# A banded-attention layer on eight cores: the weights' loads, roundings and low parts are spread over the first tiles

## The chip, the cores and the metric

The kernel runs on the 8 cores of one Trainium2 chip. Each core takes 4 of the 32 sequences and holds its own copy of all weights; the cores exchange nothing. The metric is the device time in microseconds of the slowest core. The kernel before takes 339.1 us, the median of 3 runs (338.41 to 339.25).

## What is computed

One pre-norm layer, in float32, on x of 32 x 512 x 256:

```python
x = x + attn(layernorm(x))   # q: 16 heads of 64, k and v: 4 heads; q and k rms-normed with weights;
                             # causal, window of 128 keys; softmax(q k / 8) v; then @ wo.T
h = layernorm(x)
gate = softmax(h @ gate_w.T)                     # 8 experts
t = einsum('nh,erh->ner', h, lora_U)             # rank 16
x = x + h @ weight.T + 1/16 * einsum('ne,eor,ner->no', gate, lora_V, t)
```

A product in float32 is made of three matmuls on rounded operands: each weight and each left operand is split into a high part (a copy by ACT, rounded) and a low part (plain minus high, by DVE), and TensorE adds high x high, high x low and low x high.

## The kernel before, in words

A core works on 16 tiles of 128 rows. The work of a tile is spread over about nine steps of a software pipeline: in step T each engine runs a fixed list of small functions for tiles T, T-1, T-2 and so on. The lists are written out by hand, one `step(T)` per engine (SP L227, POOL L317, ACT L461, DVE L708, TensorE L886). An engine executes its list strictly in order and each function first waits on the semaphores of its inputs, so an entry that waits holds up all entries behind it in its list. A function called for a tile outside 0 to 15 does nothing.

The path of one tile, by function: `load_x` (SP) - `x_statistics`, `x_mean_and_var`, `centre_x` (DVE) - `transpose_x` (TensorE) - `high_x` (ACT) - `low_x` (DVE) - `project_q(T, 0)`, `project_q(T, 1)`, `project_kv` (TensorE) - squares and copies (ACT), sums (DVE), `k_power`, `q_power`, `norm_q` (POOL) - transposes, `store_kT`, `store_qT` - `scores` in four groups - `mask_and_max` (DVE), `exps` (ACT), `inverse` (DVE), `norm_probs`, `norm_tails` (POOL) - transposes - `attend` - `high_y`, `low_y`, `project_out` - the second layernorm, the feed-forward product, the gate, `add_lora`, `add_x1`, `store`.

The weights come as seven parts, numbered as in `WEIGHTS` (L170): 0 and 1 are the two halves (by contraction chunk) of the first 512 query columns (256 KB each), 2 is keys and values (512 KB), 3 the second 512 query columns (512 KB), 4 the feed-forward weights (392 KB), 5 the output projection (1024 KB), 6 lora_V (128 KB). `load_weight(n)` (L208) brings part n into its place in the tile `w_plain`, `high_weights(n)` (L340) makes the high part, `low_weights(n)` (L499), `low_o_weights` (L503, part 5 in two halves) and `low_lora_weights` (L508, part 6) make the low part. In the kernel before all of this stands in `if T == 0` at the head of the lists of SP, ACT and DVE, before the first entry of any tile; on DVE the constant masks (`set_masks`) and the product of the norm weights stand there as well. The order of the loads is 2, norm weights, 5, 0, 4, 6, 3, 1, then x of tile 0. ACT rounds 6, 4, 1, 0, 2, 5, 3; DVE makes the low parts of 5a, 3, 0, 6, 4, 1, 2, 5b.

The tile `w_plain` is used a second time, for the transposed probabilities and the tails, so for tiles 0 and 1 `norm_tails` (POOL), `store_probs` and `store_tails` (ACT, DVE) also wait until the low parts of the weights that lay there are made (`weights_split`, L180). TensorE's matmuls with a weight wait for its low part in tile 0 only (for instance L780).

## Time and profile before

| | |
|---|---|
| median of 3 runs | 339.1 us |
| profiled execution, its own time | 339.4 us |
| its span on the slowest core (core 4) | 337.5 us; the other cores 334.7 to 337.4 us |
| busy in the span | PE 290.0 us (86%), ACT 236.0 (70%), DVE 215.2 (64%), POOL 210.7 (62%) |
| granted TensorE clock, mean | 0.987 |
| first matmul | at 31.25 us |
| chain that ended last | PE 77%, DVE 7%, issue 5%, ACT 3%, DMA 3% |
| DMA queue of SP | 11.03 MB in 11520 packets |

The span runs from the first to the last instruction of a core; the time of the profiled execution holds 1.9 us more than the span. Rows that begin with a number give start, duration, engine (SPq is SP's issue of a transfer, PEld TensorE's weight load), line and operation, then the tile written and the tile read; in brackets stands how long the engine was idle ahead of it and what ended that. A matmul's start is more reliable than its end.

### The profile page before, as it was taken

To read this page: it belongs to the slowest core of one execution; us is meant where nothing else is said; L and a number is where in the kernel's file an instruction comes from. 1 tells how busy PE (TensorE), PEld (TensorE's weight loads), DVE (VectorE), ACT (ScalarE), POOL (GpSimd) and SP (SyncE) were. 2 spreads that over 40 slices of the span, in tenths; PEclk is the share of its full clock that TensorE was granted. 3 is DMA by queue.
4 is the path that set the end of the run, shared out by engine and by line. 5 is a ranking of instruction groups with operands and counts; after the bars stand their busy time and mean duration, and the time that the engine had idled before them with its cause. 6 is when DMAs were issued, how large, how long until landed. Compare 5 with 4: busy or idle time off the path is not lost.

```text
span 337.5 us, 9128 instructions; the slowest of 8 cores (334.7 to 337.5 us)
## 1 busy us (share of the span) xinstructions
PE 290.0 (86%) x2848; PEld 254.1 (75%) x2848; DVE 215.2 (64%) x1026; ACT 236.0 (70%) x824; POOL 210.7 (62%) x253
## 2 busy tenths in 40 slices
PE   0001989999999999999999999999999999898863
PEld 0001767778889889898989898989898989798742
DVE  0047366594848586877767695959584948585552
ACT  1150489987887787887878787878877787885210
POOL 4000479979596849596867676767686777825000
PEclk9999999999999999999999999999999999999995
DMA  7800011101000101011010102020101010101000
GB/s 191 247 13 0 1 49 48 49 2 34 2 2 1 48 19 45 20 34 34 20 30 20 47 2 64 2 63 3 34 2 47 3 51 0 50 2 34 16 17 32
DMA packets 11568, 11.62 MB, mean 34 GB/s; under 512 B 1664, under 2 KB 10752, under 8 KB 11520
## 3 DMA queue, kind: packets, MB, share of 16 engines
q1 hardware_dynamic: 11520, 11.03, 11.4%
q8 instruction: 24, 0.39, 0.5%
q14 instruction: 24, 0.20, 0.2%
HBM read 5.25 MB, written 2.10 MB: 22 GB/s over the span
## 4 chain that ended last, share of the span: by engine, by line
PE 77%; DVE 7%; issue 5%; ACT 3%; DMA 3%; POOL 2%; SPq 2%; DVEq 0%; ACTq 0%; POOLq 0%
PE ps L763 14%; PE ps L765 12%; PE ps L764 12%; PE ps L808 9%; PE ps L841 9%; PE ps L817 8%; PE ps L769 7%; DMA w_plain<-w_qkv 3%; PE ps L849 3%; PE ps L826 2%; SPq L209 2%; DVE soft L590 1%; DVE yT_l L621 1%; DVE wqkv_l L501 1%; POOL q_r L264 1%
## 5 line engine op out<-in xcount | busy, mean ns | idle before, releaser
L413 ACT ACTIVATE soft<-soft,neg_max 128x160 f32<-128x160 f32 (+4 forms) x256 | 102.0, 408 | 12.4 <-DVE neg_max L590 12.4
L295 POOL TENSOR_TENSOR soft<-soft,rden 128x512 f32<-128x512 f32 x64 | 66.7, 1045 | 30.6 <-DVE rden L597 30.1
L264 POOL TENSOR_TENSOR q_r<-q_ms,minus_half 128x8 f32<-128x8 f32 x32 | 53.0, 1656 | 35.8 <-DVE q_ms L573 35.8
L590 DVE CUSTOM_DVE_ANT_0 soft<-ps,mask_band 128x160 f32<-128x160 f32 (+4 forms) x256 | 58.5, 299 | 3.0 <-PE ps L808 3.0
L413 ACT ACTIVATION_READ_ACCUMULATOR soft<-soft,neg_max 128x1 f32 x256 | 50.2, 196 | 0.0
L621 DVE TENSOR_TENSOR yT_l<-ps,yT_h 128x512 fp32r<-128x512 f32 x32 | 20.6, 685 | 39.0 <-ACT yT_h L440 39.0
L763 PE MATMUL ps<-wqkv_h,xT_h 128*128 128x512 f32 x96 | 42.9, 447 | 2.9 <-DVE xT_l L541 2.5
L817 PE MATMUL ps<-ident,soft 128*128 128x128 f32 x256 | 38.7, 274 | 1.4 <-DVE yT_l L621 0.9
L808 PE MATMUL ps<-kT,qT 64*128 64x160 f32 (+4 forms) x512 | 38.6, 298 | 1.5 <-DVE yT_l L621 1.3
L765 PE MATMUL ps<-wqkv_l,xT_h 128*128 128x512 f32 x96 | 39.0, 406 | 0.0
L763 PE MATMUL ps<-wo_h,yT_h 128*128 128x256 f32 x128 | 37.7, 295 | 1.4 <-DVE yT_l L621 1.4
L764 PE MATMUL ps<-wqkv_h,xT_l 128*128 128x512 f32 x96 | 38.8, 404 | 0.0
L808 PEld LDWEIGHTS ps<-kT,qT 64*128 64x128 f32 x512 | 34.7, 187 | 4.8 <-DVE yT_l L621 3.8
L765 PE MATMUL ps<-wo_l,yT_h 128*128 128x256 f32 x128 | 36.1, 282 | 0.0
L764 PE MATMUL ps<-wo_h,yT_l 128*128 128x256 f32 x128 | 36.0, 282 | 0.0
L271 POOL TENSOR_TENSOR q_raw<-q_raw,q_r 128x512 f32<-128x512 f32 x32 | 33.3, 1042 | 1.4
L769 PE MATMUL ps<-ident,xc 128*128 128x128 f32 x32 | 6.3, 281 | 31.2 <-DVE xc L529 31.2
L817 PEld LDWEIGHTS ps<-ident,soft 128*128 128x128 f32 x256 | 29.9, 141 | 3.3 <-DVE yT_l L621 1.2
L841 PEld LDWEIGHTS ps<-w_plain,v_skew 128*64 128x64 f32 x512 | 27.6, 137 | 5.6 <-issue 5.4
L841 PE MATMUL ps<-w_plain,v_skew 128*64 128x128 f32 x512 | 31.5, 276 | 0.4 <-issue 0.4
L440 ACT ACTIVATE yT_h<-ps 128x512 fp32r<-128x512 f32 x32 | 17.4, 596 | 20.7 <-PE ps L849 20.7
L769 PEld LDWEIGHTS ps<-ident,xc 128*128 128x128 f32 x32 | 4.1, 144 | 31.6 <-issue 31.2
(98 smaller groups left out, 693.0 us busy)
## 6 DMA issues: line engine op xcount, KB each, us to landing
v_skew<-v_own SPq DMA_DIRECT2D x28, 96.0 KB, 2.2
xs<-x SPq DMA_DIRECT2D x16, 128.0 KB, 2.7
out<-ob SPq DMA_DIRECT2D x16, 128.0 KB, 1.7
w_plain<-w_qkv SPq DMA_DIRECT2D x2, 512.0 KB, 8.0
w_plain<-w_o SPq DMA_DIRECT2D x1, 1024.0 KB, 11.5
v_skew<-v_own SPq DMA_DIRECT2D x28, 32.0 KB, 1.9
w_plain<-w_qkv SPq DMA_DIRECT2D x2, 256.0 KB, 11.6
w_plain<-w_ffn SPq DMA_DIRECT2D x1, 392.0 KB, 12.7
```

Source lines behind the costliest of these rows:

```text
L264: pool.tensor_tensor(q_r[:, T % DEEP, c], q_ms[:, T % DEEP, c], minus_half[:, 0:8], ALU.pow).then_inc(s_qr[n], 1)
L271: pool.tensor_tensor(q, q, q_r[:, T % DEEP, 8 * n:8 * n + 8].unsqueeze(2).to_broadcast([P, 8, HD]), ALU.mult).then_inc(s_qn[n], 1)
L295: pool.tensor_tensor(chunk, chunk, rden[:, T % DEEP, g].unsqueeze(3).to_broadcast([P, 2, 2, P]), ALU.mult).then_inc(s_pn[g], 1)
L413: last = nc.scalar.activation(probs, probs, ACT.Exp, bias=neg_max[:, T % DEEP, g, half, i:i + 1], scale=-1.0, accum_out=den[:, T % DEEP, g ...
L590: last = nc.vector.tensor_tensor_reduce(soft_of(T, g, half)[:, SPAN * i + begin:SPAN * (i + 1)], ps[:, B_S[g][half], 2 * P * i + begin:2 * ...
L763: nc.tensor.matmul(out, stat_h, mov_h, start=first, stop=False, skip_group_check=onto_ended)
L764: nc.tensor.matmul(out, stat_l, mov_h, start=False, stop=False, skip_group_check=onto_ended)
L765: return nc.tensor.matmul(out, stat_h, mov_l, start=False, stop=last, skip_group_check=onto_ended)
L769: last = nc.tensor.transpose(ps[:, bank, c * P:(c + 1) * P], src[:, c * P:(c + 1) * P], ident[:])
L808: last = nc.tensor.matmul(ps[:, B_S[g][half], 2 * P * i + begin:2 * P * i + SPAN], qT[rows, T % 2, p, n], kT[rows, p, keys + begin:keys + ...
L817: last = nc.tensor.transpose(ps[:, B_PT[g], at:at + P], soft_of(T, g, half)[:, QUARTER + P * i:QUARTER + P * (i + 1)], ident[:])
L841: last = nc.tensor.matmul(ps[HD * half:HD * half + HD, B_Y + n, P * p:P * p + P], v_skew[:, T % DEEP, m, cols], pT[:, T % 2, CHUNKS * p + ...
```

## The change

On SP, ACT and DVE the work on the weights leaves the head of the list and is placed entry by entry in steps 0 to 4. x of tile 0 is loaded first, then parts 0, 2, 1, 3, the norm weights, x of tile 1, part 5, x of tile 2, parts 4 and 6, x of tile 3. All five lists are also cut at another place (what ended a step now begins the next one), and in some places neighbours change their order: on POOL `norm_probs` of group 0 comes ahead of `norm_tails` of group 1 and of both `rstd_power`, and `norm_tails` of group 3 ahead of `q_power(T, 0)`; on ACT `store_v` comes behind `high_tg` and `high_h`; on DVE `h_var_eps` and `eps_squares` come ahead of `low_y`, `gate_t` ahead of `low_x`, `inverse` of group 2 ahead of `store_probs` of group 2 and of `x_statistics`; on TensorE `transpose_q(T - 1, 0)` comes ahead of `add_lora`. SP loads x one step earlier relative to the stores.

```diff
--- before.py
+++ after.py
@@ -225,18 +225,20 @@
                             sp.dma_start(v_skew[0:P - own, (T + 1) % DEEP, m], v_own[own:P, T % DEEP]).then_inc(s_vs[(T + 1) % DEEP], 16)
 
             def step(T):
-                if T == 0:
+                skew_values(T - 6)
+                if T == 1:
+                    load_weight(0)
                     load_weight(2)
+                    load_weight(1)
+                    load_weight(3)
                     load_norm_weights()
+                if T == 2:
                     load_weight(5)
-                    load_weight(0)
+                if T == 3:
                     load_weight(4)
                     load_weight(6)
-                    load_weight(3)
-                    load_weight(1)
+                load_x(T)
                 store(T - 9)
-                skew_values(T - 5)
-                load_x(T)
 
             for T in range(0, TILES + 9):
                 step(T)
@@ -315,21 +317,21 @@
             zero_probs()
 
             def step(T):
-                norm_probs(T - 2, 2)
-                norm_probs(T - 2, 3)
+                h_rstd_power(T - 5)
+                x_rstd_power(T)
                 norm_tails(T - 2, 1)
-                x_rstd_power(T)
-                h_rstd_power(T - 5)
-                norm_probs(T - 2, 0)
                 norm_tails(T - 2, 2)
+                norm_tails(T - 2, 3)
                 q_power(T, 0)
-                norm_tails(T - 2, 3)
                 norm_tails(T - 2, 0)
                 norm_q(T, 0)
                 norm_probs(T - 1, 1)
                 k_power(T)
                 q_power(T, 1)
                 norm_q(T, 1)
+                norm_probs(T - 1, 2)
+                norm_probs(T - 1, 3)
+                norm_probs(T - 1, 0)
 
             for T in range(0, TILES + 5):
                 step(T)
@@ -459,15 +461,16 @@
                     nc.scalar.activation(tgT_h[:, T % 2], ps[:, B_TGT, 0:P], ACT.Copy).then_inc(s_tth, 1)
 
             def step(T):
-                if T == 0:
+                if T == 1:
+                    high_weights(1)
+                    high_weights(3)
+                if T == 3:
                     high_weights(6)
+                square_q(T - 1, 0)
+                high_y(T - 4, 1)
+                high_y(T - 4, 0)
+                if T == 2:
                     high_weights(4)
-                    high_weights(1)
-                    high_weights(0)
-                    high_weights(2)
-                    high_weights(5)
-                    high_weights(3)
-                high_y(T - 4, 0)
                 copy_q(T - 1, 0)
                 store_kT(T - 2)
                 square_q(T - 1, 1)
@@ -478,17 +481,20 @@
                 exps(T - 2, 2)
                 gate_exp(T - 6)
                 square_k(T - 1)
+                if T == 0:
+                    high_weights(0)
+                    high_weights(2)
                 high_x(T)
                 store_probs(T - 3, 0)
                 store_tails(T - 3)
-                store_v(T - 1)
                 high_tg(T - 6)
                 high_h(T - 5)
+                store_v(T - 1)
                 exps(T - 2, 3)
+                if T == 1:
+                    high_weights(5)
                 store_qT(T - 1, 0)
                 exps(T - 2, 0)
-                square_q(T, 0)
-                high_y(T - 3, 1)
 
             for T in range(0, TILES + 6):
                 step(T)
@@ -706,17 +712,21 @@
                 nc.vector.tensor_scalar(qk_w[:], nw[:, 0:1], nw[:, 1:2], -float(HD) ** -0.5, ALU.mult, ALU.mult).then_inc(s_nw, 1)
 
             def step(T):
-                if T == 0:
+                if T == 4:
+                    low_lora_weights()
+                inverse(T - 4, 3)
+                inverse(T - 4, 0)
+                h_var_eps(T - 6)
+                eps_squares(T - 2)
+                low_y(T - 5, 1)
+                low_y(T - 5, 0)
+                if T == 3:
                     low_o_weights(0)
-                    low_weights(3)
-                    low_weights(0)
-                    low_lora_weights()
-                    low_weights(4)
-                    low_weights(1)
-                    low_weights(2)
+                sum_q(T - 2, 0)
+                if T == 3:
                     low_o_weights(1)
-                    set_masks()
-                    norm_weights_product()
+                centre_x(T - 1)
+                mask_and_max(T - 3, 1)
                 mask_and_max(T - 3, 2)
                 mask_and_max(T - 3, 3)
                 mask_and_max(T - 3, 0)
@@ -724,34 +734,39 @@
                 gate_max_normed(T - 7)
                 store_probs(T - 4, 3)
                 inverse(T - 3, 1)
+                sum_q(T - 2, 1)
+                sum_k(T - 2)
                 centre_h(T - 6)
                 gate_inverse(T - 7)
-                sum_q(T - 2, 1)
-                sum_k(T - 2)
                 gate_share(T - 7)
+                if T == 1:
+                    low_weights(1)
+                if T == 3:
+                    low_weights(4)
                 x_var_eps(T - 1)
+                gate_t(T - 7)
+                if T == 1:
+                    low_weights(2)
                 low_x(T - 1)
-                gate_t(T - 7)
+                inverse(T - 3, 2)
+                store_probs(T - 4, 2)
+                if T == 0:
+                    set_masks()
                 x_statistics(T)
-                store_probs(T - 4, 2)
-                inverse(T - 3, 2)
                 low_tg(T - 7)
                 low_h(T - 6)
                 norm_k(T - 2)
                 add_x1(T - 7)
                 add_x(T - 5)
                 h_statistics(T - 5)
+                h_mean_and_var(T - 5)
+                if T == 0:
+                    low_weights(0)
+                if T == 1:
+                    low_weights(3)
+                if T == 2:
+                    norm_weights_product()
                 x_mean_and_var(T)
-                inverse(T - 3, 3)
-                h_mean_and_var(T - 5)
-                inverse(T - 3, 0)
-                low_y(T - 4, 1)
-                low_y(T - 4, 0)
-                h_var_eps(T - 5)
-                eps_squares(T - 1)
-                sum_q(T - 1, 0)
-                centre_x(T)
-                mask_and_max(T - 2, 1)
 
             for T in range(0, TILES + 7):
                 step(T)
@@ -884,6 +899,19 @@
             pe.wait_ge(s_const, CONSTANTS)
 
             def step(T):
+                if live(T - 1):
+                    freed(pe, (s_qT[0], T - 2), (s_ttl, T - 7), (s_ps[0], T - 4), (s_mm[0], T - 3), (s_qc[1], T - 2))
+                    project_q(T - 1, 1)
+                if live(T - 2):
+                    freed(pe, (s_x1, T - 5), (s_mm[3], T - 3), (s_qT[1], T - 3))
+                    transpose_q(T - 2, 1)
+                if live(T - 3):
+                    freed(pe, (s_qc[0], T - 1), (s_htl, T - 6), (s_mm[0], T - 3), (s_ps[1], T - 4))
+                    transpose_probs(T - 3, 1)
+                if live(T - 2):
+                    freed(pe, (s_yl[0], T - 4), (s_ts, T - 4), (s_ps[3], T - 4), (s_mm[1], T - 3))
+                    freed(pe, (s_kT, T - 2), (s_ob, T - 7), (s_mm[1], T - 3))
+                    scores(T - 2, 1)
                 if live(T - 2):
                     freed(pe, (s_yl[0], T - 4), (s_ps[2], T - 4), (s_mm[2], T - 3))
                     freed(pe, (s_yl[0], T - 4), (s_kn, T - 2), (s_mm[2], T - 3))
@@ -928,11 +956,11 @@
                     transpose_tg(T - 6)
                 if live(T - 4):
                     project_out(T - 4, 1)
-                if live(T - 6):
-                    add_lora(T - 6)
                 if live(T - 1):
                     freed(pe, (s_ttl, T - 6), (s_ps[0], T - 3), (s_mm[0], T - 2), (s_qc[1], T - 1), (s_qT[0], T - 2))
                     transpose_q(T - 1, 0)
+                if live(T - 6):
+                    add_lora(T - 6)
                 if live(T):
                     freed(pe, (s_htl, T - 5), (s_mm[0], T - 2), (s_ps[1], T - 3), (s_qc[0], T - 1))
                     project_q(T, 0)
@@ -945,19 +973,6 @@
                 if live(T - 1):
                     freed(pe, (s_ob, T - 6), (s_mm[1], T - 2), (s_kT, T - 2))
                     transpose_k(T - 1)
-                if live(T):
-                    freed(pe, (s_qT[0], T - 1), (s_ttl, T - 6), (s_ps[0], T - 3), (s_mm[0], T - 2), (s_qc[1], T - 1))
-                    project_q(T, 1)
-                if live(T - 1):
-                    freed(pe, (s_x1, T - 4), (s_mm[3], T - 2), (s_qT[1], T - 2))
-                    transpose_q(T - 1, 1)
-                if live(T - 2):
-                    freed(pe, (s_qc[0], T), (s_htl, T - 5), (s_mm[0], T - 2), (s_ps[1], T - 3))
-                    transpose_probs(T - 2, 1)
-                if live(T - 1):
-                    freed(pe, (s_yl[0], T - 3), (s_ts, T - 3), (s_ps[3], T - 3), (s_mm[1], T - 2))
-                    freed(pe, (s_kT, T - 1), (s_ob, T - 6), (s_mm[1], T - 2))
-                    scores(T - 1, 1)
 
             for T in range(0, TILES + 6):
                 step(T)
```

## Rows read from the trace of the kernel before

**Rows 1.** The page's first line, and two stretches: busy time by engine, clock, DMA
```profile
span 337.5 us, 9128 instructions; the slowest of 8 cores (334.7 to 337.5 us)
...
45.00:64.00 19.00, 17.61 (x134) 13.68 (x132) 13.87 (x88) 18.08 (x74) 17.20 (x20) 1.00 0.10 28
...
154.70:172.30 17.60, 17.60 (x184) 15.73 (x183) 12.89 (x64) 14.41 (x52) 12.94 (x15) 1.00 0.09 25
```

**Rows 2.** The timeline of SP's issues: keys and values, part 5, x
```profile
0.74 0.45 SPq L209 DMA_DIRECT2D w_plain<-w_qkv  x1
...
1.74 0.43 SPq L209 DMA_DIRECT2D w_plain<-w_o  x1
...
9.22 4.22 SPq L201 DMA_DIRECT2D xs<-x  x5
```

**Rows 3.** These three issues alone: size, us from issue to landing
```profile
w_plain<-w_qkv SPq DMA_DIRECT2D x1, 512.0 KB, 3.9
...
w_plain<-w_o SPq DMA_DIRECT2D x1, 1024.0 KB, 11.5
...
xs<-x SPq DMA_DIRECT2D x1, 128.0 KB, 9.0
```

**Rows 4.** Two stretches of the loading; last columns: clock, DMA share, GB/s
```profile
4.00:8.00 4.00, 0.00 (x0) 0.00 (x0) 0.00 (x0) 0.00 (x0) 0.93 (x1) 1.00 0.97 244
8.00:12.00 4.00, 0.00 (x0) 0.00 (x0) 0.00 (x0) 0.00 (x0) 0.00 (x0) 1.00 0.89 222
```

**Rows 5.** Weights' high and low parts: ns min/median/max by group, or timeline
```profile
L342 ACT ACTIVATE wqkv_h<-w_plain x4: 612/834/1040, 17.9 to 21.7; 128x512 fp32r<-128x512 f32 x2, 128x1024 fp32r<-128x1024 f32 x2
L501 DVE TENSOR_TENSOR wqkv_l<-w_plain,wqkv_h x4: 681/950/1218, 22.9 to 26.5; 128x1024 fp32r<-128x1024 f32 x2, 128x512 fp32r<-128x512 f32 x2
...
16.22 0.84 ACT L342 ACTIVATE wffn_h<-w_plain 128x784 fp32r<-128x784 f32 x1
...
19.85 1.89 ACT L342 ACTIVATE wo_h<-w_plain 128x2048 fp32r<-128x2048 f32 x1
...
24.66 0.42 DVE L510 SCALAR_TENSOR_TENSOR wv_l<-w_plain,wv_h 128x256 fp32r<-128x256 f32 x1
24.99 0.97 DVE L501 TENSOR_TENSOR wffn_l<-w_plain,wffn_h 128x784 fp32r<-128x784 f32 x1
...
27.62 1.22 DVE L506 TENSOR_TENSOR wo_l<-w_plain,wo_h 128x1024 fp32r<-128x1024 f32 x1
```

**Rows 6.** The timeline from the first matmul to the sixth of the first projection
```profile
31.25 0.66 PE L769 MATMUL ps<-ident,xc 128*128 128x128 f32 x2 [31.25 <-DVE xc L529]
...
31.95 0.38 ACT L351 ACTIVATE xT_h<-ps 128x256 fp32r<-128x256 f32 x1 [9.26 <-PE ps L769]
32.36 0.42 DVE L541 TENSOR_TENSOR xT_l<-ps,xT_h 128x256 fp32r<-128x256 f32 x1 [1.20 <-ACT xT_h L351]
...
32.84 0.80 PE L763 MATMUL ps<-wqkv_h,xT_h 128*128 128x512 f32 x1 [0.93 <-DVE xT_l L541]
...
35.14 0.63 PE L765 MATMUL ps<-wqkv_l,xT_h 128*128 128x512 f32 x1
```

**Rows 7.** The timeline of tiles 0 to 2, where entries are inserted
```profile
40.84 0.60 ACT L405 ACTIVATE qT<-ps 128x512 f32<-128x512 f32 x1
...
42.90 0.60 ACT L388 ACTIVATE squares<-ps 128x512 f32<-128x512 f32 x1 [1.46 <-PE ps L765]
...
43.53 0.69 DVE L573 TENSOR_REDUCE q_ms<-squares 128x8 f32<-128x520 f32 x1 [1.14 <-ACT squares L388]
...
45.90 0.26 DVE L590 CUSTOM_DVE_ANT_0 soft<-ps,mask_band 128x96 f32<-128x96 f32 x1 [1.26 <-PE ps L808]
...
50.37 0.42 DVE L541 TENSOR_TENSOR xT_l<-ps,xT_h 128x256 fp32r<-128x256 f32 x1
...
50.94 0.47 PE L763 MATMUL ps<-wqkv_h,xT_h 128*128 128x512 f32 x1 [1.15 <-DVE xT_l L541]
```

**Rows 8.** POOL's longest idle time within one steady period
```profile
156.36 1.69 POOL L264 TENSOR_TENSOR q_r<-q_ms,minus_half 128x8 f32<-128x8 f32 x1 [2.56 <-DVE q_ms L573]
```

## The prediction

> **What bounds the kernel now.** I read the page first for the share of each engine, then the table of stretches, then the timeline of the first 55 us, because the diff touches the start. The reader is to see two regimes. From tile 3 on TensorE is busy without a gap: in the steady period from 154.70 to 172.30 us it is busy 17.60 of 17.60 us, at a granted clock of 1.00, while ACT, DVE and POOL are busy 14.41, 12.89 and 12.94 us [rows 1]. There only TensorE's own work counts. Before that stands a start in which TensorE does nothing at all: its first matmul begins at 31.25 us, ended by the wait for the centred x of tile 0 [rows 6]. Between the two lie tiles 0 to 2, in which TensorE is busy 17.61 of 19.00 us, but ACT 18.08 and POOL 17.20 too [rows 1]: there three engines are near their limit.
>
> The 31.25 us are made of loads and of splitting. The last load ahead of the tiles, x of tile 0, is issued at 9.22 and lands 9.0 us later, at 18.2 [rows 2, 3]. The DVE list first makes low parts of all weights, up to 27.62 + 1.22 = 28.8 us [rows 5], then the masks, and only then looks at x. Of the seven parts only four are needed for q, k and v; the output, feed-forward and lora_V parts are needed by later steps.
>
> **The change part by part.** The time is given as TensorE's start on the first projection, which is at 32.84 us before [rows 6].
>
> *Loads.* Ahead of part 1, which completes what `project_q(0, 0)` needs, now stand 128 KB of x, 256 KB (part 0), 512 KB (part 2); with part 1 this is 1152 KB. The profile bounds its landing. Before, the first 512 KB landed at 0.74 + 3.9 = 4.6 us [rows 2, 3]. The other 640 KB (0.655 MB) take at least 2.7 us at 244 GB/s [rows 4], so 7.3 us; part 5, 1024 KB, landed at 1.74 + 11.5 = 13.2, that is 8.6 us after the first 512 KB, and at that pace 640 KB take 5.4 us more, so 10.0 us. I take 8.0, nearer to the fast end, since the slow pace is that of rows of 256 floats (part 5 in the code), while parts 0 to 3 have rows of 512 like the first 512 KB, which landed in 3.9 us. Part 3 (512 KB more): 9.4 to 14.3, taken 10.3. Part 2 by the same lines: 6.2 to 7.9, taken 6.5.
>
> A rule bears on this: the Trainium skill, DMA: Bandwidth & Descriptors, section Queues, rings and completion order, says that a transfer is split over up to 16 rings and that completion is not first-in-first-out for an issuing engine. The trace agrees: from 4 to 12 us the engines moved 244 and 222 GB/s, 1.86 MB [rows 4], and part 5, alone at the head of the queue with 1.05 MB, landed only at 13.2. By strict order the sum would stand on the 7.3 us end, by this rule nearer the 10.0 us end.
>
> *The first projection.* I walk the new lists. DVE sets the masks and takes the statistics of x while part 0 arrives. Part 0 is the second transfer (384 KB with x), landed by 4.6 at the latest pace for 512 KB; ACT rounds it in 0.61 us, DVE makes its low part in 0.68 [rows 5], then mean and centring, about 0.5, so that the transpose is issued at about 6.5 and ends at 7.2. ACT meanwhile rounds part 2 (1.04 us, 6.5 to 7.5), copies `high_x` (0.38, to 7.9) and then rounds part 1, from 8.0. From there the chain is ACT 0.61, DVE low part of 1 (0.68), low part of 2 (1.22), `low_x` (0.42), with some 0.15 of handover: 3.1 us [rows 5, 6]. The first projection starts at 11.1, against 32.84: 21.7 us earlier. With part 1 at 7.3 ACT is the limit (start of the rounding at 7.5 or a little less) and the start 10.5 (22.3 earlier); with part 1 at 10.0 it is 13.1 (19.7 earlier). x of tile 1 and part 3 come next on DVE (0.42 + 1.22). With part 3 at 10.3, ACT ends its rounding at 11.3 and DVE the low part at 12.6, before the six matmuls of the first projection end (the sixth started 2.3 us after the first, at 35.14 [rows 6], and took about 0.4 more, so 2.7 us, at 13.8): hidden. If part 3 lands at 14.3 the low part is ready at 16.6, and TensorE waits 0.9 us after its late start at 13.1.
>
> *What is inserted in tiles 0 to 2.* ACT: part 5 (1.89 us) behind `store_v(0)`, part 4 (0.84) ahead of `copy_q(1, 0)`, part 6 a step later (256 columns, about 0.4). DVE: two halves of part 5 (2.44) around `sum_q(1, 0)`, part 4 (0.97) ahead of `low_x(2)`, part 6 (0.42) at the head of step 4 [rows 5]. Nothing of it waits for a transfer: ACT comes to part 5 at 40.84 - 21.7 = 19.1 on the new clock, and even before, with 3200 KB up to and including the first x, all had landed by 18.2 [rows 2, 3, 7]; part 5 ends the first 2816 KB.
> In the old clock, so that each row can be compared: ACT's 1.89 us run from 40.84 to 42.7, of which 1.46 us were idle before [rows 7]; `store_qT(0, 0)` then ends at 43.3 and the squares start at 43.3 for 42.90, so +0.4. With part 4 the copies, `store_kT` and `store_qT` end about 0.7 later; the exponentials start about 0.4 later. DVE: low part 5a 42.8 to 44.0, the sum to 44.7 (its row: 43.53 + 0.69 = 44.2), low part 5b to 45.8, centring to 46.2, where `mask_and_max` started at 45.90 after 1.26 us of idling [rows 7]: +0.3. With ACT's +0.4 the sum of k comes 0.4 late, then 0.97 us of part 4 stand in front of `low_x(2)`, which ran at 50.37: now at 51.7. TensorE waited for just that: 1.15 us of idle time at 50.94 [rows 7]. So `project_q(2, 0)` slips by 1.3 us. Part 6 on DVE (0.42) falls into waits for exponentials. POOL's `norm_tails(0)` waits for part 6, but DVE makes it ahead of `inverse(0, 3)`, and POOL runs its queue of `norm_probs` then.
> I take +1.3 us. The ends: 0, if later idle time takes it up (TensorE was idle 19.00 - 17.61 = 1.4 us in this stretch [rows 1]), and 3.8 us, if all of DVE's insertions (2.44 + 0.97 + 0.42) delay TensorE one for one.
>
> *Orders changed in all tiles.* At 0. TensorE has no idle time in the steady period [rows 1]; its swap of `transpose_q` and `add_lora` moves the same matmuls. POOL's `norm_probs` of group 0 now stands ahead of the two `rstd_power`, delaying them by its 1.04 us plus its wait, but POOL later idles 2.56 us before `q_power` [rows 8], which covers both. DVE and ACT have 4.7 and 3.2 us free per period [rows 1]. If this cover were gone, each microsecond of stall would count some 12 times. SP's earlier x loads cost nothing: a tile's x is used steps later. The tail keeps its work; +-0.3 us.
>
> *Sum.* -21.7 + 1.3 = -20.4 us. The profiled execution took 339.4 for a span of 337.5 [rows 1]; its span would become 317.1 and its time 319.0. The median of the runs is 0.3 lower, 339.1, so 318.7 us.
>
> **The rivals.**
> (a) *The landings are slow or mixed.* Part 1 at 10.0, part 3 at 14.3, with +0.9 behind it: -19.7 + 0.9 + 1.3 = -17.5, 321.6 us. For it: part 5's pace in the trace and the rule above; against it: the first 512 KB in 3.9 us [rows 3]. The slowest core counts, which favours it.
> (b) *The insertions count in full.* Three engines are near their limit in tiles 0 to 2 [rows 1], so a late entry is not caught up: -21.7 + 3.8 = -17.9, 321.2 us. Against it: the idle times of 1.46, 1.14 and 1.26 us just where the entries stand [rows 7].
> (c) *Fast and absorbed.* -22.3 + 0, 316.8 us.
> (d) *The description is not what the lists do, and the steady period suffers.* The cyclic order is not kept everywhere, as said. The mechanism for slower: POOL, in order, waits for the inverse of group 0 ahead of `h_rstd` and `x_rstd`, these reach the gate and `store_v` late, and TensorE stalls once per tile. At 0.5 us per period over 12 periods this is +6, 324.7 us; it takes 20.4 / 12 = 1.7 us per period to lose the gain, and 2 us per period gives 339.1 - 20.4 + 24 = 342.7, slower. For it: POOL is in order and on the path; against it: POOL idles 2.56 us in one piece there and 4.7 us per period [rows 1, 8], more than what is put ahead.
>
> **How the numbers follow.** Forecast 0.5; (a) 0.17; (b) 0.12; (c) 0.12; (d) mild 0.05, (d) slower 0.04. The range from 316.2 to 322.8 holds the forecast, (a), (b) and (c), with the 0.3 us of the tail and 0.3 us of run scatter on either side, and a little for (a) and (b) together. One run-to-run difference of about 0.3% (1 us) is what counts as no change here. Faster takes all but (d) slower and what sits between: 0.94; same 0.02; slower 0.04.
>
> **What would show each step.** In the profile after: the first matmul of the q projection near 11 us (10.5 to 13.1); the landing of part 1 between 7.3 and 10.0; the wait of TensorE for `low_x(2)` longer than 1.15 us, with the low part of part 4 right ahead of it on DVE; `high_weights(5)` without a wait for its transfer; a steady period of 17.3 to 17.6 us with TensorE without gaps. The prediction is wrong if a period shows TensorE idle, if ACT stands waiting for a transfer behind `store_v(0)`, or if the first projection starts much past 13 us.

## The result, and the profile after

The changed kernel takes 318.62 us (median of 4 runs, 318.02 to 319.43) against 339.0 us beside it: ratio 0.940, 95% interval 0.9375 to 0.943. The profiled execution took 318.2 us, its span is 316.3. The forecast was 318.7. The total is right; two of its terms were not, and they nearly cancel, as the rest of this document shows. Medians leave out the executions in which the cores of a die ran at a clearly lower clock (one each of `splits_only`, `filled` and `early2_filled`, at 368.8, 335.3 and 353.3 us, and two of the kernel before in the last round).

The page of the changed kernel (core 4): its first line, busy time, the slices of TensorE, and the chain of waits. Timelines are of the slowest core by span where no other is named; for the changed kernel that is core 5, whose span is also 316.3 us.

```profile
span 316.3 us, 9128 instructions; the slowest of 8 cores (315.0 to 316.3 us)
PE 289.5 (92%) x2848; PEld 253.9 (80%) x2848; DVE 223.5 (71%) x1026; ACT 236.7 (75%) x824; POOL 213.8 (68%) x253
...
PE   0597999999999999999999999999999999898853
...
PE 84%; DVE 5%; ACT 5%; issue 2%; DMA 2%; POOL 1%; SPq 0%; DVEq 0%; ACTq 0%; POOLq 0%
```

TensorE does the same work (289.5 us for 290.0) in a span that is 21.2 us shorter. DVE's busy time rose by 8 us for the same 1026 instructions. From the groups of instructions by line, before and changed: the eight copies into `mask_band` 1.3 and 6.0 us (two of them overlap, so their 2.5 us count twice in the 6.0), `eps_squares` (16) 3.7 and 5.8, `centre_h` (16) 5.3 and 6.4, the low part of part 6 0.4 and 1.0. A busy engine here is also one that waits inside an instruction, beside POOL, as two examples below show.

The timeline of the changed kernel's first 13.3 us (columns as in rows 2 and 6):

```profile
1.18 1.88 SPq L209 DMA_DIRECT2D w_plain<-w_qkv  x4
...
2.44 2.52 DVE L707 COPY mask_band<-bar_later 32x32 f32<-32x32 f32 x1
...
2.70 2.23 POOL L303 MEMSET soft<- 128x2560 f32 x1
...
5.61 0.63 ACT L344 ACTIVATE wqkv_h<-w_plain 128x512 fp32r<-128x512 f32 x1 [3.60 <-DMA w_plain<-w_qkv]
...
7.60 0.66 PE L784 MATMUL ps<-ident,xc 128*128 128x128 f32 x2 [7.60 <-DVE xc L535]
...
8.09 1.06 ACT L344 ACTIVATE wqkv_h<-w_plain 128x1024 fp32r<-128x1024 f32 x1 [1.84 <-DMA w_plain<-w_qkv]
...
9.31 0.62 ACT L344 ACTIVATE wqkv_h<-w_plain 128x512 fp32r<-128x512 f32 x1
...
10.40 1.06 ACT L344 ACTIVATE wqkv_h<-w_plain 128x1024 fp32r<-128x1024 f32 x1 [0.47 <-DMA w_plain<-w_qkv]
...
12.24 0.79 PE L778 MATMUL ps<-wqkv_h,xT_h 128*128 128x512 f32 x1 [3.99 <-DVE xT_l L547]
...
12.84 0.63 PE L779 MATMUL ps<-wqkv_h,xT_l 128*128 128x512 f32 x1
...
13.26 0.63 PE L780 MATMUL ps<-wqkv_l,xT_h 128*128 128x512 f32 x1
```

The four roundings on ACT are parts 0, 2, 1, 3. Three of them end a wait for a transfer: part 0 landed at 5.6, part 2 at 8.1, part 3 at 10.4 us; part 1 had landed (at 8.4) by the time ACT came to it. The first projection starts at 12.24 us, against 32.84 before [rows 6]: 20.6 us earlier. One core is not exact to a microsecond: on the eight cores of this execution and the eight of `after_again`, a second measurement of the same kernel below, the first projection starts between 11.44 and 12.24 us, and in the kernel before between 30.61 and 32.84.

Where the rest of the gain came from is seen by the first matmul of `attend` of each tile, a mark that TensorE passes 16 times. Read from the two timelines, in us:

| | first projection | attend(0) | attend(1) | attend(2) | attend(15) |
|---|---|---|---|---|---|
| before | 32.84 | 64.44 | 81.33 | 97.71 | 313.67 |
| changed | 12.24 | 44.69 | 60.62 | 76.82 | 292.36 |
| earlier by | 20.60 | 19.75 | 20.71 | 20.89 | 21.31 |

So 0.85 us were lost up to attend(0), 0.96 were won between attend(0) and attend(1), and 0.6 more on the rest of the way. The 0.96 are the same on every core (16.88 to 16.90 us before, 15.94 to 15.95 changed); the rest is not: by the medians of the eight cores the way from attend(1) to attend(15) is 0.35 us shorter.

### The profile page after: what moved, and what is told of

It reads as the page before. It is cut to its first block, busy times and chain, and to the rows that moved or that the text cites. A ratio compares the mean times of both kernels' runs of the same rounds, so it can differ in the third digit from the quotient of the medians.

```text
span 316.3 us, 9128 instructions; the slowest of 8 cores (315.0 to 316.3 us)
## 1 busy us (share of the span) xinstructions
PE 289.5 (92%) x2848; PEld 253.9 (80%) x2848; DVE 223.5 (71%) x1026; ACT 236.7 (75%) x824; POOL 213.8 (68%) x253
## 4 chain that ended last, share of the span: by engine, by line
PE 84%; DVE 5%; ACT 5%; issue 2%; DMA 2%; POOL 1%; SPq 0%; DVEq 0%; ACTq 0%; POOLq 0%
PE ps L778 15%; PE ps L780 14%; PE ps L779 14%; PE ps L823 11%; PE ps L856 9%; PE ps L832 9%; PE ps L784 8%; PE ps L864 3%; PE ps L841 2%; DMA w_plain<-w_qkv 2%; ACT soft L415 2%; DVE soft L596 1%; DVE yT_l L627 1%; DVE ob L700 1%; DVE wqkv_l L507 1%
## 5 line engine op out<-in xcount | busy, mean ns | idle before, releaser
L415 ACT ACTIVATION_READ_ACCUMULATOR soft<-soft,neg_max 128x1 f32 x256 | 49.5, 193 | 0.0
L778 PE MATMUL ps<-wqkv_h,xT_h 128*128 128x512 f32 x96 | 42.1, 439 | 6.3 <-DVE xT_l L547 6.0
L627 DVE TENSOR_TENSOR yT_l<-ps,yT_h 128x512 fp32r<-128x512 f32 x32 | 20.6, 687 | 32.0 <-ACT yT_h L442 32.0
L612 DVE COPY w_plain<-ps 128x512 f32<-128x512 f32 x32 | 22.1, 690 | 7.2 <-PE ps L832 7.0
L778 PEld LDWEIGHTS ps<-wqkv_h,xT_h 128*128 128x128 f32 x96 | 18.8, 195 | 10.4 <-DVE xT_l L547 4.1
```

Source lines behind the costliest of these rows:

```text
L415: last = nc.scalar.activation(probs, probs, ACT.Exp, bias=neg_max[:, T % DEEP, g, half, i:i + 1], scale=-1.0, accum_out=den[:, T % DEEP, g ...
L778: nc.tensor.matmul(out, stat_h, mov_h, start=first, stop=False, skip_group_check=onto_ended)
```

## The experiments

**Taking the change apart.** Four kernels, compared on one chip: the new orders of neighbours without the placement (`orders_only`), the placement without the new orders (`placement_only`), only SP's list (`loads_only`), and everything but SP's list (`splits_only`). The kernel before took 338.86 us beside them.

orders_only, in short:

```diff
 def step(T):                  # ACT, DVE; SP as before
+    if T == 0: all loads, roundings and low parts, as in the kernel before
-    if T == 1: high_weights(1) ...
     # all other entries, on every engine, as in the changed kernel
```

> The kernel before, with loads, roundings and low parts at the head as they were, but the new order of all other entries on POOL, ACT, DVE and TensorE. Theory A (the gain is the earlier start alone; the regained 0.96 us of tiles 0 and 1 comes from slack of the other engines): 339.0 us, within 0.5, first q projection still near 32 us, steady period 17.6. Rival B (the new orders of neighbours remove stalls): 0.5 to 1.5 us faster, 337.5 to 338.5, with attend(0) to attend(1) shorter than 16.89 us. Rival D of the prediction (new POOL order stalls): 342 or more.

Measured: 337.92 us, ratio 0.9971 (0.996 to 0.9982). First projection at 32.56; attend(0) to attend(1) 15.93 us (15.93 to 15.95 on all cores), as in the changed kernel, against 16.89 before. Theory A fell: the regained time is not slack, it is the orders.

placement_only, in short (one swap of DVE's list; likewise the other swaps on DVE, `store_v` on ACT, `add_lora` on TensorE, POOL's list):

```diff
-    h_var_eps(T - 6)
-    eps_squares(T - 2)
     low_y(T - 5, 1)
     low_y(T - 5, 0)
+    h_var_eps(T - 6)
+    eps_squares(T - 2)
```

> The changed placement of loads, roundings and low parts, but with the old relative order of all other entries. Theory A: 318.6 us, within 0.5; TensorE waits about 2.0 us for low_x(2) and attend(0) to attend(1) is near 15.9 us. Rival B (orders): 319.5 to 320.5 with attend(0) to attend(1) near 16.9 us, since what orders give back is missing.

Measured: 320.34 us, ratio 0.9454 (0.9434 to 0.9474); attend(0) to attend(1) 16.64 us on the profiled core, which with one other had a stretch at a lower clock, told below, and 16.88 or 16.89 us on the remaining six. Rival B holds here too, time and interval. The traces point to one instruction. The timeline of the kernel before, around 69 us, DVE with POOL and TensorE:

```profile
68.20 1.29 DVE L621 TENSOR_TENSOR yT_l<-ps,yT_h 128x512 fp32r<-128x512 f32 x2 [1.58 <-ACT yT_h L440]
69.34 1.04 POOL L295 TENSOR_TENSOR soft<-soft,rden 128x512 f32<-128x512 f32 x1
69.40 1.02 DVE L551 TENSOR_SCALAR squares<-x_mv 128x20 f32<-128x20 f32 x1
70.52 0.69 DVE L573 TENSOR_REDUCE q_ms<-squares 128x8 f32<-128x520 f32 x1
...
72.51 0.66 PE L817 MATMUL ps<-ident,soft 128*128 128x128 f32 x4 [0.47 <-DVE neg_max L590]
...
73.48 0.50 PE L763 MATMUL ps<-wqkv_h,xT_h 128*128 128x512 f32 x1 [0.32 <-DVE neg_max L590]
```

and orders_only at the same place:

```profile
65.94 3.04 POOL L295 TENSOR_TENSOR soft<-soft,rden 128x512 f32<-128x512 f32 x3
66.09 0.93 DVE L551 TENSOR_SCALAR squares<-x_mv 128x20 f32<-128x20 f32 x1
...
67.67 1.29 DVE L621 TENSOR_TENSOR yT_l<-ps,yT_h 128x512 fp32r<-128x512 f32 x2 [0.65 <-ACT yT_h L440]
...
68.87 0.68 DVE L573 TENSOR_REDUCE q_ms<-squares 128x8 f32<-128x520 f32 x1
```

The reader is to see that `eps_squares` on 20 columns took 1.02 us, and ended at 70.42, just as POOL's multiplication did (69.34 + 1.04 = 70.38). In the kernel before it stood between `low_y` and the sums, maxima and scores that TensorE waits for; now it stands ahead of `low_y`, where DVE waits for ACT anyway: that wait fell from 1.58 to 0.65 us, and TensorE's two waits for maxima, 0.47 and 0.32 us, are gone. The other 15 of these instructions took 0.15 to 0.23 us in the kernel before, so it happened in one tile only, but there on all eight cores (1.02 to 1.03 us). No run moves this instruction alone. The multiplication beside it, `norm_probs` of group 0, also moved: in orders_only it runs in one piece with two others, ahead of `x_rstd_power`. So that the orders give the 0.96 us is shown; that it goes through this instruction is read from the traces, and which of the two swaps is enough was not tried. (In the changed kernel five of the 16 take 0.67 to 0.93 us. Four of them stand where DVE next waits for ACT; the one at 34.63 us does not, and the way from `project_q(2, 0)` to attend(0) is still 13.47 us, against 13.50 before.)

loads_only replaces SP's list in the kernel before by the new one, splits_only does the reverse:

```diff
 # loads_only: the kernel before, SP
-    store(T - 9); skew_values(T - 5); load_x(T)       # at T = 0: parts 2, 5, 0, 4, 6, 3, 1, then x
+    skew_values(T - 6); ...; load_x(T); store(T - 9)  # x, parts 0, 2, 1, 3, x, 5, x, 4, 6, x
```

> The kernel before with only SP's new list of loads (x of tile 0 first). Theory (the head block of DVE is what holds the tiles): the low parts of all seven parts still come before x, so the first q projection stays near 30 to 33 us and the time at 336 to 340. Rival (the late x, landed at 18.2 us, was what held it): the projection moves to 20 us or less and the time to 328 or less.

> The changed kernel with SP's old list of loads. Theory: part 1 is the last weight to land (17.8 us) and x lands at 18.2, so the first q projection starts about 18.5 + 3.7 = 22 us and the time is 318.6 + (22 - 12.2) = 328 to 329 us. Rival (loads matter little, lists of ACT and DVE do all): 319 to 322 us.

Measured: loads_only 340.83 us (ratio 1.0059, 1.0036 to 1.0081), first projection at 34.05; splits_only 330.04 us (0.9749, 0.9703 to 0.9796), first projection at 22.73. The theory holds in kind for both. The new loads alone cost 2.0 us, a little more than expected: in the old list ACT begins with parts 6 and 4, which now land last. The other lists alone give 8.8 us; together with the loads it is 20. The two edits are worth little one by one, since each leaves the other's queue in front of x. Splits_only came 0.9 us above the 329.1 that its first projection gives; three of its cores, the slowest among them, had a second stretch at the lower clock, told below.

**What is inserted, the start, the clock.** Four kernels on one chip, before 338.79 us beside them.

> The changed kernel once more, beside the next three on the same chip: 318.6 us, within 0.5.

Measured: 319.07 us, ratio 0.9425 (0.9406 to 0.9443).

```diff
 # low4_later, DVE
-    if T == 3: low_weights(4)
     x_var_eps(T - 1); gate_t(T - 7); low_x(T - 1)
+    if T == 3: low_weights(4)
```

> The changed kernel with the low part of part 4 on DVE behind low_x(2) instead of ahead of it. Theory A (what is inserted delays TensorE once and is given back by slack later): TensorE's wait for low_x(2) falls from 2.00 to about 1.1 us, attend(0) comes 0.9 us earlier, but attend(1) only 0 to 0.3 us, and the time is within 0.3 of the changed kernel. Rival C (an inserted entry counts in full): 0.9 us faster than the changed kernel.

Measured: 318.56 us, ratio 0.9406 (0.9389 to 0.9422). TensorE's wait for `low_x(2)` fell from 2.00 to 1.12 us. The timeline of the changed kernel at this wait, and that of low4_later:

```profile
29.71 0.97 DVE L507 TENSOR_TENSOR wffn_l<-w_plain,wffn_h 128x784 fp32r<-128x784 f32 x1
...
31.22 0.47 PE L778 MATMUL ps<-wqkv_h,xT_h 128*128 128x512 f32 x1 [2.00 <-DVE xT_l L547]
```

```profile
30.67 0.48 PE L778 MATMUL ps<-wqkv_h,xT_h 128*128 128x512 f32 x1 [1.12 <-DVE xT_l L547]
```

A part of the gain goes soon after: from `project_q(2, 0)` to attend(0) it is 13.78 us, 13.47 in the changed kernel. What is late at attend(0) is never given back: attend(0) to attend(1) stays 15.94 us. The time lies 0.5 us under after_again and equals the changed kernel's first measurement, with overlapping intervals, so neither theory is shown: the runs can't tell 0.3 from 0.9. Of theory A, the giving back after attend(0) did not happen.

```diff
 # early_start
 # SP: load parts in the order 0, 1, 3, 2
 # ACT: high_x(0) first, then roundings of 0, 1, 3, 2
 # DVE: x_mean_and_var(0), centre_x(0), low_x(0), then low parts 0, 1, 3; x_statistics(1); low part 2
 # POOL: zero_values(), zero_probs() behind x_rstd_power(0)
```

> The changed kernel with x of tile 0 centred, transposed and split before any weight is rounded, loads in the order 0, 1, 3, 2, and POOL's zeroing behind x_rstd(0). If the landing of part 2 ahead of part 1 and ACT's rounding of it hold the start: the first q projection starts at 8 to 9 us instead of 12.2, but q1 waits for part 3 (about 11 us) and kv for part 2 (about 13.6 instead of 17.3), so 2.5 to 3.7 us faster, 315 to 316. If the transfers land by total bytes whatever their order or DVE and POOL get in each other's way: less than 1 us.

Measured: 317.03 us, ratio 0.9363 (0.9343 to 0.9383): 2.0 us under after_again, less than the 2.5 to 3.7 expected, though the first projection came at 7.18 us, 5.1 us earlier. The timeline of early_start shows one cause:

```profile
7.18 0.77 PE L776 MATMUL ps<-wqkv_h,xT_h 128*128 128x512 f32 x1 [1.81 <-DVE wqkv_l L506]
...
12.18 0.43 DVE L520 BATCH_NORM_STATS2 x_stats<-xs 128x6 f32<-128x256 f32 x1 [1.45 <-DMA xs<-x]
12.53 1.21 DVE L506 TENSOR_TENSOR wqkv_l<-w_plain,wqkv_h 128x1024 fp32r<-128x1024 f32 x1
...
14.79 1.69 POOL L266 TENSOR_TENSOR q_r<-q_ms,minus_half 128x8 f32<-128x8 f32 x1 [6.89 <-DVE q_ms L578]
...
17.74 0.63 PE L782 MATMUL ps<-ident,q_raw 128*128 128x128 f32 x4 [1.17 <-POOL q_raw L273]
```

The sum for q(0, 0), which POOL's power waits for, stood on DVE behind the statistics of x of tile 1, which landed at 12.2 us, and behind the low part of part 2. The clock is another: four of the eight cores, the profiled one too, had a second stretch at the lower level around 30 us. The profiled core's, columns as in [rows 1]:

```profile
28.00:32.00 4.00, 3.21 (x10) 2.58 (x11) 2.44 (x8) 3.85 (x18) 3.92 (x4) 0.67 0.29 86
```

```diff
 # warm: the changed kernel, TensorE, ahead of its list
     pe.wait_ge(s_const, CONSTANTS)
+    for _ in range(40):
+        nc.tensor.matmul(ps[:, 3, 0:P], ident[:], ident[:], start=True, stop=True)
```

> The changed kernel with 40 matmuls of the identity by itself into a free bank before TensorE's list, so that the array is busy ahead of the first projection. The first projections run at 0.427 us from start to start of a matmul until 17.1 us and at 0.233 us after. If the 1.2 GHz level in that stretch costs time: starts 0.233 us apart earlier, 1 to 2 us faster than the changed kernel. If ACT, DVE and POOL bound tile 0 and 1: within 0.3 of it.

Measured: 324.81 us, ratio 0.9589 (0.9569 to 0.9609), 5.7 us slower than after_again. It doesn't test the theory, since I had sized the filling wrongly: the 40 matmuls appear as 80 records and lasted to 13 us, so that x's transpose, due at 7.6, waited for them. TensorE then stood for another 3.25 us, and the projection ran at the slow level all the same. Timeline of warm, and its stretch of 16 to 20 us:

```profile
2.35 10.82 PE L901 MATMUL ps<-ident 128*128 128x128 f32 x80 [2.35 <-POOL bar_earlier L314]
13.01 0.38 PE L784 MATMUL ps<-ident,xc 128*128 128x128 f32 x2
16.64 0.79 PE L778 MATMUL ps<-wqkv_h,xT_h 128*128 128x512 f32 x1 [3.25 <-DVE xT_l L547]
17.23 0.63 PE L779 MATMUL ps<-wqkv_h,xT_l 128*128 128x512 f32 x1
...
16.00:20.00 4.00, 3.36 (x8) 2.68 (x9) 2.21 (x6) 0.40 (x1) 0.66 (x1) 0.50 0.26 93
```

**The second round of the same.** Four kernels on one chip, before 339.27 us beside them.

```diff
 # zero_later: the changed kernel, POOL
-    zero_values(); zero_probs()          # ahead of the list
+    if T == 0: zero_values(); zero_probs()   # behind x_rstd_power(0)
```

> The changed kernel with POOL's two zeroing fills (0.52 and 2.23 us) behind x_rstd(0) instead of at the head. If the fill and the mask copies of DVE hold each other up (a copy of 32x32 took 2.52 us beside the fill, 0.17 us alone), the masks end at 3.6 instead of 5.9 us; the first projection still waits for parts 0, 2 and 1, so it stays at 12 us and the time within 0.4 of the changed kernel. Rival (the masks held the start): projection 1 to 2 us earlier and as much off the time.

Measured: 318.56 us, ratio 0.9384 (0.9367 to 0.9401). The first transpose came at 6.86 instead of 7.60 us on the profiled cores, though on the eight cores it now varies from 6.11 to 7.79 (7.53 to 7.60 in the changed kernel). The first projection is at 11.54 us; the medians of the eight cores are 11.58 and 11.71, so it did not move. The time is within 0.1 of the changed kernel's first measurement and 0.5 of its second: the first case. DVE's timeline of zero_later:

```profile
2.44 0.10 DVE L707 COPY mask_band<-bar_later 32x32 f32<-32x32 f32 x1
2.47 0.15 DVE L708 COPY mask_band<-bar_earlier 32x32 f32<-32x32 f32 x1
```

In the changed kernel a copy of this kind took 2.52 us and ended at 4.96, when POOL's fill of 2.23 us ended (4.93). Without the fill beside it, it takes 0.10.

```diff
 # filled: the changed kernel, TensorE; keep_busy(bank, n): n matmuls of ident by ident
+    if T == 0: keep_busy(B_Q[0], 10)
+    if T == 2: keep_busy(B_Q[0], 8)
     project_q(T, 0)
```

> The changed kernel with matmuls of the identity by itself only where TensorE waits: 10 between the first transpose and the first projection, 8 ahead of project_q(2, 0). Clock theory (TensorE at 1.2 GHz in the first projections, and again on some cores after the wait for low_x(2), decides the slowest core): matmuls 0.233 us apart from the first projection on, no second stretch at a granted clock under 0.9, 1 to 2.5 us faster than the changed kernel. Rival (ACT, DVE, POOL bound these tiles): within 0.3.

Measured: 317.1 us, ratio 0.9338 (0.932 to 0.9355). Against zero_later on the same chip (0.9384) it is 1.4 us faster, against after_again 2.0: the clock theory holds. Timeline of filled:

```profile
8.00 4.48 PE L789 MATMUL ps<-ident 128*128 128x128 f32 x20
12.12 0.77 PE L778 MATMUL ps<-wqkv_h,xT_h 128*128 128x512 f32 x1
12.70 0.63 PE L779 MATMUL ps<-wqkv_h,xT_l 128*128 128x512 f32 x1
13.12 0.58 PE L780 MATMUL ps<-wqkv_l,xT_h 128*128 128x512 f32 x1
13.55 0.40 PE L778 MATMUL ps<-wqkv_h,xT_h 128*128 128x512 f32 x1
...
18.82 0.63 PE L784 MATMUL ps<-ident,q_raw 128*128 128x128 f32 x4 [1.39 <-POOL q_raw L273]
```

From 13.55 us on the matmuls start 0.233 us apart, in the changed kernel only from 17.09 on. On all eight cores of filled the spacing is 0.233 us by the fourth matmul, and no core shows a second stretch. Part of it goes into a wait for POOL's `norm_q` (1.39 us, 0.48 in the changed kernel), so the gain at attend(0) is 1.34 us (1.4 by the medians of the eight cores). The two fillings were not tried one by one; but as the changed kernel's profiled execution has no second stretch either, this gain is that of the first stretch.

```diff
 # early2: early_start, and
 # ACT: rounding of part 2 behind copy_q(0, 0)
 # DVE: low part 3; eps_squares(0); sum_q(0, 0); x_statistics(1); ...; low part 2
 # DVE: low part 4 behind low_x(2)
```

> early_start with the roundings of part 2 behind copy_q(0, 0), the sum for q(0, 0) right behind the low part of part 3, and the low part of part 4 behind low_x(2). If the sum standing behind x of tile 1 (landed 12.2 us) and the low part of part 2 is what ate the early start, q_power(0, 0) starts at 11.6 instead of 14.8 us and attend(0) 1 to 2 us earlier: 315.0 to 316.0 us. If the landings of parts 3 and 2 bound it, within 0.5 of early_start (317.0).

> early2 with 6 matmuls of the identity ahead of the first transpose, 4 ahead of the first projection and 5 ahead of project_q(2, 0). Clock theory: another 1 to 2.5 us off early2, 313 to 315. Rival: as early2.

Measured: early2 315.90 us, ratio 0.9307 (0.9293 to 0.9321); early2_filled 315.7 us, ratio 0.9303 (0.9287 to 0.932). In early2 the power for q(0, 0) starts at 11.86 us and attend(0) at 42.01 (42.96 in early_start). Against the cores of early_start without a slow stretch around 30 us it is 1.1 us earlier, by the medians: so the order of DVE's list had eaten that part of the early start, and the slow stretch, which no core of early2 shows, up to 0.8 us more on the others. The clock theory's gain did not come here, though no core of early2_filled shows the lower level in its first projections for more than a few matmuls. TensorE in early2 waits ahead of each of its first three projections for a low part (2.15, 0.36 and 0.46 us), and in early2_filled the matmuls are faster and the second and third wait are longer. The timeline of early2, and that of early2_filled:

```profile
7.51 0.76 PE L781 MATMUL ps<-wqkv_h,xT_h 128*128 128x512 f32 x1 [2.15 <-DVE wqkv_l L507]
...
10.77 0.76 PE L781 MATMUL ps<-wqkv_h,xT_h 128*128 128x512 f32 x1 [0.36 <-DVE wqkv_l L507]
...
13.90 0.47 PE L781 MATMUL ps<-wqkv_h,xT_h 128*128 128x512 f32 x1 [0.46 <-DVE wqkv_l L507]
```

```profile
7.51 0.47 PE L781 MATMUL ps<-wqkv_h,xT_h 128*128 128x512 f32 x1 [0.92 <-DVE wqkv_l L507]
...
10.58 0.47 PE L781 MATMUL ps<-wqkv_h,xT_h 128*128 128x512 f32 x1 [1.43 <-DVE wqkv_l L507]
...
13.37 0.47 PE L781 MATMUL ps<-wqkv_h,xT_h 128*128 128x512 f32 x1 [1.15 <-DVE wqkv_l L507]
```

early2 is about 3 us faster than the changed kernel (0.9307 against 0.9403 and 0.9425, no overlap), and some 23 us faster than the kernel before.

**A second stretch at the lower clock.** The spans of a kernel's cores differ by 1 to 4 us, and the metric takes the slowest. A part of that is the clock. Core 6 of after_again, timeline and two stretches:

```profile
31.00 0.60 PE L778 MATMUL ps<-wqkv_h,xT_h 128*128 128x512 f32 x1 [1.99 <-DVE xT_l L547]
31.40 0.63 PE L779 MATMUL ps<-wqkv_h,xT_l 128*128 128x512 f32 x1
31.82 0.63 PE L780 MATMUL ps<-wqkv_l,xT_h 128*128 128x512 f32 x1
...
31.00:34.00 3.00, 3.00 (x9) 2.31 (x10) 1.45 (x4) 2.52 (x13) 2.92 (x3) 0.53 0.41 110
34.00:37.00 3.00, 3.00 (x21) 2.47 (x22) 2.27 (x6) 2.37 (x6) 3.00 (x4) 0.90 0.06 19
```

After the wait of 1.99 us for `low_x(2)` the granted clock was 0.53, near the 1.2 GHz level, and the matmuls ran 0.427 us apart instead of 0.233. This core and core 7 (0.50) had spans of 316.9 us, the other six 314.9 to 315.9. The price can be read without the rest of the start: from `project_q(2, 0)` to attend(0) these two cores take 14.18 us, the other six 13.47, and 0.12 more to attend(1), together 0.8 us. In the profiled execution of the changed kernel no core shows it. By their mean clocks its four runs differ in the same way: in the two longer ones (319.06 and 319.43 us) three cores each have a mean granted clock of 0.980, which is also that of cores 6 and 7 here, and in the two shorter ones (318.02 and 318.18) none is under 0.983. In placement_only cores 3 and 4 had it (0.60 and 0.63; spans 318.4 and 319.0, the other six at most 316.9). In filled, where TensorE has work in that wait, all eight cores show 1.00 there.

## Why the prediction was right, and where it was not

*The bound.* Right: TensorE without idle time in the steady period. The stretch of the changed kernel that answers to [rows 1]:

```profile
164.10:181.70 17.60, 17.60 (x185) 15.75 (x184) 13.72 (x64) 14.03 (x50) 12.92 (x15) 1.00 0.11 31
```

*The loads.* Part 2 landed at 8.1 us, outside the stated 6.2 to 7.9, and part 0 at 5.6, where I had put 4.6 as the latest. The bounds were drawn from the first 512 KB of the kernel before [rows 3]; here the first 384 KB took a microsecond more than 512 KB there. This core had the latest part 2, though: on the other cores it landed at 7.0 to 7.8. Part 1 (8.0 forecast, 8.4 measured) and part 3 (10.3 and 10.4) were near, and both lie nearer the fast end of their range than the slow one. The Trainium skill, DMA: Bandwidth & Descriptors, section Queues, rings and completion order, says that completion is not first-in-first-out. In this trace the transfers landed in the order of their issue, but overlapped: part 1, 256 KB, landed 0.4 us behind part 2, which one after the other would need 700 GB/s, twice the most that the engines moved in any 2 us of the loading (355 GB/s).

*The first projection.* This term was mis-sized: 12.24 for 11.1 us, so 20.6 us won instead of 21.7, within the stated 10.5 to 13.1. Two steps of the walk were late. On the profiled core ACT came late to part 1 (9.31 for 8.0) because part 2, which it rounds first, landed late. On cores 3, 6 and 7, where part 2 landed at 7.0 to 7.3, the start was still at 11.45, since ACT's next entry, `high_x(0)`, waits for x's transpose, and that came at 7.5 us on every core for a forecast 6.5: the masks, which the walk let end while part 0 arrives, lasted to 5.9 us, as two of their copies stood beside POOL's fill to 4.96. Zeroing later removes the wait of the masks, but then x is held by part 0, whose low part stands ahead of the centring, and the start hardly moves (zero_later).

*The insertions.* `project_q(2, 0)` slipped by (31.22 - 12.24) - (50.94 - 32.84) = 0.88 us against 1.3 (0.7 by the medians of the eight cores). The mechanism was right: TensorE's wait for `low_x(2)` grew from 1.15 [rows 7] to 2.00, with the low part of part 4 just ahead of it on DVE, and moving that alone brought the wait to 1.12. The forecast took this slip for the whole price, and so it was: nothing of it was made up later. ACT rounded part 5 without a wait for its transfer, as said.

*The orders.* This step failed. I priced the changed orders at nothing because TensorE has no idle time in the steady period. But tiles 0 and 1 are not in the steady period, and there the old orders cost TensorE 0.96 us, by the traces through DVE's `eps_squares`; orders_only is 0.9 us faster. From attend(1) on, 0.18 us come between attend(1) and attend(2), on every core (16.38 to 16.2). Orders_only shows it too, placement_only and the kernel before do not, so it belongs to the orders; which swap gives it was not tried, and stays open. The remaining 0.4 us are 0.05 us in most tiles (17.65 to 17.60, 17.30 to 17.25) on this core of the kernel before; by the medians of its eight cores they are under 0.2.

*The sum.* Forecast were -21.7 us up to the first projection and +1.3 after it; measured -20.6, and -0.7 from there to attend(15), which gives -21.3 (the span: -21.2). The medians differ by 20.4; the 0.8 between is the run-to-run spread, about 1 us, and at least in part the second slow stretch, which by the mean clocks two of the four runs had and the profiled one had not. So the exact hit is partly luck: 1.1 too little won at the start, 2.0 more than forecast after it, and 0.8 of that not in the medians.

*The rivals.* Slow landings (a) did not happen in its size: it had part 1 at 10.0 and part 3 at 14.3 us, for 8.4 and 10.4. The insertions in full (b) did not happen, and neither did (c), fast and absorbed: the start was later than its 10.5 us and the slip was not absorbed. The steady period did not suffer (d); the new order of POOL cost nothing that any run shows.

## What to carry to other kernels

When work leaves the head of a list, loads and lists have to move together: one alone was worth +2 and -9 us, both -20. After such a change look at each entry in the first tiles that stands behind a transfer or another engine, and ask who waits behind it: early2 got about three more microseconds by that, of which early_start had only two. One core's timeline is not enough to judge half a microsecond: the first projection of the same kernel varies by 0.8 us from core to core, while the time from one `attend` to the next repeats far more closely (attend(0) to attend(1) to 0.01) and is the better mark. Price a swap of neighbours in the tiles where the engines are near their limit, not in the steady period.

## What the runs showed of the hardware

*A small instruction on DVE can be held up for the whole of one on POOL.* A 32x32 copy on DVE took 2.52 us beside a fill on POOL and 0.10 without it; a 20-column operation took 1.02 us beside a multiplication of POOL, with both ending together. Not every DVE instruction is held: the 32 sums `q_ms` have a mean of 687 ns in the kernel before and 676 in the changed one. The Trainium skill, SBUF — State Buffer, section SBUF: two separate sides, says that the port pair the two share is an exclusive lock held for the whole instruction, that some instructions of DVE need it, and that the loser blocks; by that rule the waits end with the other's instruction, and the traces agree to 0.04 us.

*TensorE's clock in the first tiles.* The first projections run with starts 0.427 us apart for 512 columns, which is 1.2 GHz, for 2.7 to 5.6 us on the eight cores of the changed kernel (12.24 to 17.09 on the profiled one) and up to 6.1 us in low4_later (12.01 to 18.11), even though the table's clock column says 1.00 that early. The kernel before pays it too (32.84 to 38.49), so little of the change's gain comes from it. Later, a wait of 2.0 us in a stretch with other short waits was followed by the lower level on some cores and not on others. Where it was, it cost 0.8 us. Ten small matmuls put into the wait ahead of the first projection brought the upper level by its fourth matmul, 40 of them that ended 3.25 us ahead of it did not. The work put into the waits gave 1.4 us where TensorE was the bound, and nothing where it waited for low parts.
